# Results of the last expert stage added and sent slot by slot instead of in groups of four

### What does this kernel compute?

```python
def _L3_ffn_ref(x, scale, centroids, up_w, down_w):
    skip = x
    xn = _rms_norm(x, scale)
    ids = jnp.argmin(_dist2(xn, centroids), axis=-1)
    out = jnp.zeros_like(x)
    for e in range(N_EXPERTS):
        h = jnp.einsum('bsd,dh->bsh', xn, up_w[e])
        a, g = jnp.split(h, 2, axis=-1)
        y = jnp.einsum('bsh,hd->bsd', a * jax.nn.silu(g), down_w[e])
        out = jnp.where((ids == e)[..., None], y, out)
    return out + skip
...
x = x + _L3_ffn_ref(x, ...)
```

### What does the change do?

The down product of a slot goes to the first 128 columns of one of the two banks, by turns of slots. VectorE adds each slot by itself, and the copy of a group's token numbers is made at its first slot instead of at its last. The counter f_yo counts slots, and the waits on it are recast: a down product waits for the add two slots before it, and a group's fetch waits for the last slot of the group four before it. GpSimd waits for each slot and sends it; in the first half (slots 1 to 22) a small memset stands before each send.

```diff
--- before.py
+++ after.py
@@ -304,7 +304,7 @@
         f_et, f_ec = sig("f_et", F0=NGF, F1=16, F3=NG3), sig("f_ec", F0=NGF, F1=16, F3=NG3)
         f_up = sig("f_up", F0=NS, F1=64, F3=NS3)
         f_hA, f_hV = sig("f_hA", F0=NS, F1=32, F3=NS3), sig("f_hV", F1=32, F3=NS3)
-        f_dn, f_yo = sig("f_dn", F0=NS, F1=16, F3=NS3), sig("f_yo", F0=NGF, F1=16, F3=NG3)
+        f_dn, f_yo = sig("f_dn", F0=NS, F1=16, F3=NS3), sig("f_yo", F0=NGF, F1=16, F3=NS3)
         q_nm, q_z, q_ab, q_out, q_Y, q_xr = (sig(n, F2=NBK) for n in ("q_nm", "q_z", "q_ab", "q_out", "q_Y", "q_xr"))
         n_fx, n_xs, n_nx = (sig(n, F3=NP) for n in ("n_fx", "n_xs", "n_nx"))
         n_tab, n_ht, n_hcA, n_hcV = sig("n_tab", F0=2, F3=2), sig("n_ht", F3=NS3), sig("n_hcA", F3=NS3 // 2), sig("n_hcV", F3=NS3 - NS3 // 2)
@@ -352,7 +352,10 @@
         def sp_fetch(q, L, i, c, n):
 
             ring = ring_of(L, i, n)
-            q.wait_ge(f_yo if L == "F3" else f_et, L, i - 4)
+            if L == "F3" and i >= 4:
+                q.wait_ge(f_yo, L, sum(GROUPS3[i - 4]) - 1)
+            elif L == "F0":
+                q.wait_ge(f_et, L, i - 4)
             c += 64 * int(L == "F0")
             q.e.dma_start(ring,
                           SP[L][0][128 * c:128 * (c + n), :].rearrange("(c p) d -> p c d", p=128)).then_inc(*fetched[i % 4].up)
@@ -1090,12 +1093,10 @@
                 ins.then_inc(*n_ht.up)
 
             def down(c):
-                g = GROUP3_OF[c]
-                k_ = c - GROUPS3[g][0]
                 p.wait_ge(n_hcV, L, c // 2) if c % 2 == 0 else p.wait_ge(n_hcA, L, c // 2)
-                p.wait_ge(f_yo, L, g - 2)
+                p.wait_ge(f_yo, L, c - 2)
                 for k in range(2):
-                    ins = T.matmul(YB[g % 2][:, 128 * k_:128 * k_ + 128], hT[c % 3][:, 128 * k:128 * k + 128],
+                    ins = T.matmul(YB[c % 2][:, 0:128], hT[c % 3][:, 128 * k:128 * k + 128],
                                    big2[:, bass.ds(expert[c] * 256 + 128 * k, 128)], start=k == 0, stop=k == 1)
                 ins.then_inc(*f_dn.up)
 
@@ -2409,17 +2410,18 @@
                     d.wait_ge(f_dn, L, c - 3)
                     V.tensor_copy(hT[c % 3], b1p[:, 0:256]).then_inc(*n_hcV.up)
                 c = i - 4
-                if 0 <= c < NS3 and c == sum(GROUPS3[GROUP3_OF[c]]) - 1:
+                if 0 <= c < NS3:
                     g = GROUP3_OF[c]
                     n = GROUPS3[g][1]
+                    k_ = c - GROUPS3[g][0]
                     ring = ring_of(L, g, n)
-                    d.tick(V.tensor_copy(idxT[:, g, 0:n], ring[:, :, 256].bitcast(mybir.dt.uint32)))
+                    if k_ == 0:
+                        d.tick(V.tensor_copy(idxT[:, g, 0:n], ring[:, :, 256].bitcast(mybir.dt.uint32)))
                     d.wait_ge(f_dn, L, c)
                     if g >= NO3:
                         d.wait_ge(sent[g % NO3], L, GROUPS3[g - NO3][1] - 1)
                     d.after(d.n)
-                    V.tensor_tensor(results3(g), YB[g % 2][:, 0:128 * n].rearrange("p (c d) -> p c d", c=n), ring[:, :, 128:256],
-                                    ALU.add).then_inc(*f_yo.up)
+                    V.tensor_tensor(results3(g)[:, k_, :], YB[c % 2][:, 0:128], ring[:, k_, 128:256], ALU.add).then_inc(*f_yo.up)
 
         def dve_program(e):
             d = Eng(e, own["dve"])
@@ -2692,8 +2694,10 @@
                 if t >= HALF3 + 6:
                     pool_pause(g)
             for i in range(NG3):
-                g.wait_ge(f_yo, L, i)
                 for j in range(GROUPS3[i][1]):
+                    g.wait_ge(f_yo, L, GROUPS3[i][0] + j)
+                    if 0 < GROUPS3[i][0] + j < SLOTS3[0]:
+                        pool_pause(g)
                     G.indirect_dma_start(to, bass.IndirectOffsetOnAxis(ap=idxT[:, i, j:j + 1], axis=0), results3(i)[:, j, :], None,
                                          bounds_check=128 * NT - 1, oob_is_err=False).then_inc(*sent[i % NO3].up)
```

### What did one profiled run look like?

One profiled execution on the slowest core, in us unless ns is written; L12 is line 12 of the kernel. 1 busy time (PEld: TensorE's weight loads), 2 busy tenths in 40 slices (PEclk: granted clock), 3 DMA queues, 4 the chain that ended last, 5 costly groups with the idle time before them and its releaser, 6 DMA issues.

```text
span 1381.0 us, 31394 instructions
## 1 busy us (share of the span) xinstructions
PE 1138.1 (82%) x11715; PEld 906.2 (66%) x11715; DVE 914.3 (66%) x2235; ACT 768.1 (56%) x1651; POOL 779.7 (56%) x820
## 2 busy tenths in 40 slices
PE   5999884998977777785898799896789999877785
PEld 4777663998965555565686477675667777764453
DVE  6888864210247999975224688999878988875232
ACT  3677552765666767651221478774256777754231
POOL 3666475543416888476625677742355665563745
PEclk9999986999997868655899699997799999986898
DMA  9960002232343113011223100003000000012321
GB/s 322 234 160 2 2 23 62 86 89 83 95 123 81 47 35 90 13 31 40 57 74 98 44 15 21 22 2 91 2 1 2 2 2 2 2 55 85 106 81 37
DMA packets 91014, 83.53 MB, mean 60 GB/s; under 512 B 8647, under 2 KB 79948, under 8 KB 90736
## 3 DMA queue, kind: packets, MB, share of 16 engines
q1 hardware_dynamic: 79920, 59.12, 15.6%
q0 software_dynamic: 10944, 22.39, 5.3%
HBM read 46.24 MB, written 36.15 MB: 60 GB/s over the span
## 4 chain that ended last, share of the span: by engine, by line
PE 51%; DVE 21%; POOL 11%; issue 9%; ACT 4%; another core or an unknown queue 2%; DMA 1%; POOLq 0%; SPq 0%; ACTq 0%; DVEq 0%
PE bP L623 5%; PE bS L703 4%; PE b L727 4%; PE bS L614 3%; POOL uni L2517 3%; PE bP L716 3%; POOL gb L2467 3%; DVE rt L103 3%; PE bP L1023 2%; POOL F_xbuf L2649 2%; PE bS L848 2%; PE bS L1078 2%; PE bP L857 2%; DVE uni L1846 2%
## 5 line engine op out<-in xcount | busy, mean ns | idle before, releaser
L2517 POOL TENSOR_TENSOR uni<-uni,mx 128x1024 f32<-128x1024 f32 x96 | 182.6, 1902 | 159.1 <-DVE mx L1855 111.2
L2649 POOL DMA_INDIRECT F_xbuf<-rows,idxS x128 | 126.2, 986 | 78.2 <-issue 21.9
L703 PE MATMUL bS<-uni,Qx 64*64 64x256 f32 x1536 | 126.5, 451 | 45.1 <-ACT uni L1180 38.9
L2467 POOL DMA_INDIRECT gb<-F_ybuf,idxG x104 | 106.2, 1021 | 68.6 <-issue 32.0
L727 PE MATMUL b<-Vall,uni 128*64 128x18 f32 x3072 | 118.8, 221 | 20.7 <-ACT uni L1227 15.4
L727 PEld LDWEIGHTS b<-Vall,uni 128*64 128x64 f32 x3072 | 109.9, 151 | 32.8 <-ACT uni L1227 16.4
L1227 ACT ACTIVATE uni<-bP 128x512 f32<-128x512 f32 x192 | 106.3, 594 | 42.5 <-PE bP L716 39.9
L716 PE MATMUL bP<-k_ident,uni 128*128 128x128 f32 x768 | 122.9, 312 | 5.2 <-ACT uni L1221 5.0
L1221 ACT ACTIVATE uni<-uni 128x1024 f32<-128x1024 f32 x96 | 101.4, 1056 | 31.4 <-POOL uni L2517 30.9
L716 PEld LDWEIGHTS bP<-k_ident,uni 128*128 128x128 f32 x768 | 103.3, 163 | 19.9 <-issue 12.9
L703 PEld LDWEIGHTS bS<-uni,Qx 64*64 64x64 f32 x1536 | 56.5, 151 | 78.0 <-ACT uni L1180 43.6
(11 more groups left out here) (342 smaller groups left out, 3021.7 us busy)
## 6 DMA issues: line engine op xcount, KB each, us to landing
F_xbuf<-zero SPq DMA_DIRECT2D x1, 5911.0 KB, 34.4
uni<-F_xbuf SPq DMA_DIRECT2D x10, 514.0 KB
F_xbuf<-zero SPq DMA_DIRECT2D x1, 4992.0 KB, 16.9
uni<-F_xbuf SPq DMA_DIRECT2D x18, 256.0 KB
F_ybuf<-uni SPq DMA_DIRECT2D x18, 256.0 KB
uni<-ctx_dram SPq DMA_DIRECT2D x32, 128.0 KB
F_ybuf<-uni SPq DMA_DIRECT2D x16, 168.0 KB
big<-ctx_dram SPq DMA_DIRECT2D x4, 512.0 KB, 9.3
```

Source lines behind the costliest of these rows:

```text
L703: ins = T.matmul(o, pQx[v % 2][e][rows_, 128 * i + 64 * b:128 * i + 64 * b + 64], kx[rows_, :, tk], start=True, stop=True)
L2467: G.indirect_dma_start(gb[n], None, rows_, bass.IndirectOffsetOnAxis(ap=idxG[:, t, c:c + 1], axis=0)).then_inc(*gathered[n].up)
L2517: g.raises(G.tensor_tensor(s3, s3, mx3[t % 3][:, :].unsqueeze(2).to_broadcast([128, 16, 64]), ALU.subtract), b_sb, L, t)
L2649: G.indirect_dma_start(SP[L][0], bass.IndirectOffsetOnAxis(ap=idxS[:, t, c:c + 1], axis=0), rows3[:, t, :] if L == "F3" else XA[:, t, :], ...
```

### How fast was the old version?

| what | value |
|---|---|
| time, median of 3 runs | 1379.18 us (1377.06 to 1383.96) |
| profiled execution, its own time | 1382.79 us |
| its span | 1381.0 us |
| TensorE busy in the span | 1138.1 us (82%) |
| VectorE busy | 914.3 us (66%) |
| GpSimd busy | 779.7 us (56%) |
| output scatters (L2697) | 46, 983 ns each, 45.2 us |
| GpSimd idle just before them | 35.9 us, 23.6 of it released by the group add L2421 |

### What was expected?

TensorE was taken as the limit in the last stage's steady part, GpSimd's send backlog at its end; 3.9 us off the last send, or 3 us if the last add stays late, led to 1375.5 us, range 1370 to 1381.

### Did it help?

The edit saved 0.57% of the run time.

| | kernel before | changed kernel |
|---|---|---|
| time, median of 42 runs each | 1379.73 us | 1371.54 us |
| ratio, 95% interval | | 0.9943 (0.9926 to 0.9960) |
| span of the profiled execution | 1381.0 us | 1365.5 us |
| last cast of scatter indices (VectorE), where the last stage's second half of tokens is placed | 1270.35 us | 1263.40 us |
| from it to the end of TensorE's last down product | 94.61 us | 90.32 us |

The account below looks back on a forecast made before the run.

Parts of the forecast that it names:

- The backlog at the end: End of the last stage: GpSimd works off about 9 us of held sends; removing this puts the last send 3.9 us earlier.
- The added work is off the path: Last stage, VectorE: 46 adds instead of 12, some 8 us more over 90 us, each fitting under the next up product.
- the add two slots back: Last stage: TensorE waits for the add two slots back, which ends well before; no size given.
- one term, the end: Last send at 1369.2 instead of 1373.08, 3.9 us less; 3 us remain if the last add's late start stays.
- strongest counter-case: First half: sends spread among the next groups' fetches delay those, TensorE waits, time near 1388 us; chance of slower 0.08.
- The warning sign: End of the last stage: last add started 3.8 us after its product on an unnamed release; if that stays, 3 us remain.

### Why was the prediction right about the end and missed as much again in the middle?

The main cause of the measured 8.2 us (1379.73 to 1371.54 us, ratio 0.9943) is in GpSimd's chain of output sends, the indirect DMAs that scatter the finished slots of 128 rows. It has two parts of about the same size in the two traces: the gap between TensorE's last product and the last send is 4.3 us shorter, and TensorE's last product comes 4.3 us earlier, because sends spread out no longer delay ScalarE and VectorE in the middle of the stage.

- **The backlog at the end: right, and well sized.** The prediction said that sends held until their group of four is whole leave GpSimd eleven sends behind TensorE, and that slot-wise sends take 3.9 us off. The gap from TensorE's last product to the last send fell from 8.12 to 3.83 us, 4.3 us. With the last two groups alone slot by slot the gap was 3.99 us and the time 3.6 us less (ratio 0.9974, 0.9942 to 1.0006).
- **"The added work is off the path": right in the changed kernel, but with little room.** The adds took 0.28 to 0.29 us each, and TensorE was busy for all of 20 us in the steady part, as before. The prediction also said that the add two slots back, for which a down product waits, ends well before. That held in the changed kernel; with the memsets before the sends left out the time was the same (ratio 0.9946 against 0.9943), but in its trace TensorE waited 1.22 and 1.46 us for such adds at the end.
- **What it left out: the sends of the first half were taken to have no effect on TensorE's progress, but for the worse.** The prediction's sum had one term, the end, and its strongest counter-case was that sends spread among the fetches would delay TensorE. They do the opposite. In the kernel before, an unbroken run of seven sends (1325.85 to 1333.62 us) goes with a hold, a stretch in which an engine starts late although all that it needs is done: ScalarE starts a copy 3.5 us after TensorE finished what it needs, and VectorE's next multiply comes after 6.0 us instead of 1.5 to 2.0. The changed kernel sends each slot as it is ready, and this hold is gone (copy after 0.44 us of idle time). From the transpose ("turn") of the sixth fetched group to that of the twelfth TensorE needs 38.64 us instead of 45.89. Of these 7.25 us 4.4 are less waiting and 2.8 less busy time for the same products: in the kernel before the granted clock fell to 0.57 for 4 us, behind an earlier hold, and in the changed kernel it was 1.00 throughout. Part is given back earlier: the sixth turn comes 2.8 us later, where seven slots are ready when GpSimd's scatters of the second half's rows end, and are sent in one run, and a hold stands there (slot 12 takes 4.3 us instead of 1.2). With 0.2 us lost after the twelfth turn, TensorE ends 4.3 us earlier.
- **That the sends do this, and not the adds or the banks, the traces show.** With slot-wise adds but the first half's sends held for their group, the stretch was 44.88 us again. With grouped adds and those sends left out it was 38.64 us and the time 11.5 us less. With grouped adds and sends, and only a break of 2.2 us put into two long runs, both of their holds were gone, and another appeared in the new run of eight that the break had made. The stretch was 38.6 to 39.1 us in four kernels and 44.4 to 45.9 in five, one trace each. The times are less clear: with the held sends the time was that of the kernel before (ratio 0.9995, 0.9970 to 1.0020), although the shorter gap at the end, 3.85 us, should have left it about 4 us under. This isn't explained; the interval just reaches 4.2 us less. With the first half alone slot by slot the time was 3.6 us less, with an interval that reaches none (0.9939 to 1.0008).
- **The warning sign was in the rows.** The prediction saw that the last add began 3.8 us after its product on a release without a name, and only asked whether this would stay. It was a hold too: it fell into the run of eleven sends. In the changed kernel the sends ahead of the last six are spread, and the add began 0.24 us after its product.
- **Time and chances.** The forecast was 1375.5 us with a range of 1370 to 1381, and 0.74 for within 0.5% against 0.18 for faster by more; measured was 1371.54 us, 0.57% less (0.40 to 0.74% by the ratio's interval). The point lies 4 us off, by the missing term. No term of the sum led to the low part of the range, so that the range held the time is in part luck.

### What carries over to other kernels?

When results leave in batches through one engine, count how many sends stand behind the last product: the batch sets that tail, not the send (here 8.12 us with groups of four and 3.83 us slot by slot). And look at the spacing of indirect sends from GpSimd, not only at their number: where ScalarE or VectorE waits several us for an unnamed release while all that it needs is done, see whether GpSimd is in a long unbroken run. Breaking one run helps only if it isn't pushed into the next.

### What did the runs show of the hardware?

- **Runs of indirect sends go with late starts of other engines.** Among the output sends nearly every run of seven or more sends 1.29 us apart, beside which ScalarE or VectorE had work, went with a hold: waits of 2 to 6 us, mostly on an unnamed release, the first of them beginning about 4 to 7.5 us into the run (kernel before: run from 1325.85, hold from 1330.53; with the first half's sends left out: run from 1350.46, hold from 1354.80). The one exception is the last run of seven with the second half slot-wise (from 1358.04), where the last add began only 1.1 us after its product. Memsets between the sends don't prevent it: a run of seven 1.48 us apart (changed kernel, 1286.13 to 1294.99) went with waits of 1.7 to 3.4 us. Runs of four with over 2 us to the next had none, but for the first group's, right behind the row scatters. Runs of five and six were mixed. Two runs of four with 0.8 us between them behaved as one run of eight (kernel before, 1301.90 to 1311.42), and four and three with 0.55 us between them likewise (slot-wise adds, first half's sends held for their group). TensorE went on in a hold until it lacked input, and GpSimd's own sends kept their 0.98 us. Slots 8 and 9 take 4.3 to 7.8 us each in all traces, beside the 16 row scatters 1.27 to 1.46 us apart that every kernel has at the start of the second half; that these waits have the same cause wasn't tested.
- **Mechanism: open.** No run here tells whether the signal, the instruction or its start is late. By the program the held copy waits for two signals of TensorE alone, and the add held for 5.78 us for no send to land. The Trainium skill, page "Perfetto Trace Analysis", section "Summary: the profiler window per engine type", says that for VectorE and ScalarE the time in which a semaphore's new value spreads is not in the profile; the traces agree so far as the holds show up as idle time with no named cause (3.88 us at ScalarE's copy).
- **In the hold that was looked at bandwidth was not short.** In the hold of 5.78 us (1354.8 to 1360.6, first half's sends left out) the queues moved 32 GB/s, all of it sends, so no fetch took part either; the steady window of the changed kernel, without a hold, moved 78 GB/s. The Trainium skill, page "SBUF — State Buffer", section "Who interferes with whom", says that a DMA never contends with a compute engine for the memory's ports. The traces don't contradict that as a statement on ports, but beside long runs of indirect sends the compute engines do wait, for 3.88 us in the row of ScalarE's copy.
